# Attention row sums: partial sums merged by accumulating DMA transfers, with input loads issued first and sums of squares on column groups

### What does this kernel compute?

```python
# _gn: group norm over 32 groups of 8 channels, no weights
# layer 0: 8 heads of 32 columns, 3136 tokens of one image attend to each other
qkv = einsum('bhwc,cd->bhwd', _gn(x), w_qkv)      # -> q, k, v, each (b, 8, 3136, 32)
attn = softmax(einsum('bnqd,bnkd->bnqk', q * 32**-0.25, k * 32**-0.25), axis=-1)
x = x + einsum('bhwc,cd->bhwd', einsum('bnqk,bnkd->bnqd', attn, v), w_proj)
# layer 1: attention along each row of the image, sigmoid in place of softmax
f, g, h = _gn(x) @ Wf + bf, _gn(x) @ Wg + bg, _gn(x) @ Wh + bh
x = x + einsum('bhij,bhjo->bhio', sigmoid(einsum('bhik,bhjk->bhij', f, g)), h)
```

### What does the change do?

In part b's fast form the two accumulators become `total` (three slots) and `other` (two). Once a unit is over, GpSimd issues two transfers from SBUF to SBUF that add to what is there: the unit's last tile onto `total`, then `other` onto `total`. The row sums of unit u - 2 are formed in unit u, at tile 2, by four matmuls in place of twelve, and their copy by ScalarE stands between the two exponentials of that tile; reciprocal and scaling move to tiles 9 and 17. The last unit forms those of the one before it later in the same unit. In part a the four sums of squares of a chunk are written to four column groups of one bank, with one maximum for the four. At the start the block that made the constants is gone: GpSimd makes them inside part a, TensorE waits for them, and SyncE issues the seven loads of the first image before the other semaphores are set and before the weights are loaded. In all three parts every engine sets its own semaphores. The exact form follows in the same places; it does not run with these inputs.

```diff
-        item_max = sb("item_max", [P, NQ])
+        chunk_max = sb("chunk_max", [P, NC])
...
-                for s in sems:
+                for s in x_loaded:
...
                 for c in range(NC):
                     load_x(0, c)
-                    if c == 0:
-                        sp.dma_start(w[:], w_qkv.rearrange("(h p) n -> p h n", p=P)).then_inc(w_loaded, 16)
+                for s in sems["SP"]:
+                    if s not in x_loaded:
+                        sp.sem_inc(s, START)
+                sp.dma_start(w[:], w_qkv.rearrange("(h p) n -> p h n", p=P)).then_inc(w_loaded, 16)
...
-                def head_norms(b, i):
-                    pe.wait_ge(squared, START + NQ * b + i + 1)
-                    pe.wait_ge(max_taken, START + NQ * b + i)
-                    nc.tensor.matmul(bank_n[:, 0:CW], k["head_sum_bf"][:], square[:, i % SR, :],
-                                     start=True, stop=True).then_inc(summed, 1)
+                def head_norms(b, c):
+                    pe.wait_ge(squared, START + NQ * b + 4 * (c + 1))
+                    pe.wait_ge(max_taken, START + NC * b + c)
+                    for j in range(4):
+                        last = nc.tensor.matmul(bank_n[j * HD:(j + 1) * HD, 0:CW], k["head_of_32_bf"][:],
+                                                square[:, (4 * c + j) % SR, :], start=True, stop=True)
+                    last.then_inc(summed, 1)
...
-                        if i >= 3:
-                            head_norms(b, i - 3)
+                        if i % 4 == 1 and i > 4:
+                            head_norms(b, i // 4 - 1)
...
+                pe.wait_ge(k["made"], IDENT_MADE)
                 for c in range(NC):
                     transposes(0, c)
+                pe.wait_ge(k["made"], AVERAGE_MADE)
                 gn.average_means(pe, 0)
                 gn.average_spread(pe, 0)
                 pe.wait_ge(w_split, START + 2)
+                pe.wait_ge(k["made"], HEADS_MADE)
...
+                make_consts(nc, k, pool)
...
-                def take_max(b, i):
-                    dve.wait_ge(summed, START + NQ * b + i + 1)
-                    v.reduce_max(item_max[:, i:i + 1], bank_n[:, 0:CW], AX.X).then_inc(max_taken, 1)
+                def take_max(b, c):
+                    dve.wait_ge(summed, START + NC * b + c + 1)
+                    v.reduce_max(chunk_max[:, c:c + 1], bank_n[:, 0:CW], AX.X).then_inc(max_taken, 1)
...
-    SUMS_AT = 3
-    INVERT_AT, SCALE_AT = 12, 20
+    SUMS_AT, INVERT_AT, SCALE_AT = 2, 9, 17
+    LATE_SUMS, LATE_INVERT, LATE_SCALE = 13, 19, NK - 1
...
-        part = sb("part", [P, 2, 2, HG, CW])
+        total = sb("total", [P, 3, HG, CW])
+        other = sb("other", [P, 2, HG, CW])
...
-                    if u:
-                        store_att(u - 1)
+                    if u > 1:
+                        store_att(u - 2)
...
+        def unit_at(u, kt, early, late):
+
+            if kt == early and u > 1:
+                return u - 2
+            return u - 1 if kt == late and u == UNITS - 1 else None
+
+        def merged_sums(pe, u, side):
+
+            pe.wait_ge(merged, 16 * (u + 1))
+            sum_ps = scores[:, 3 * side, 0:CW]
+            for h in range(HG):
+                last = nc.tensor.matmul(sum_ps[h * HD:(h + 1) * HD], k["ones"][:], total[:, u % 3, h, :],
+                                        start=True, stop=True)
+            last.then_inc(summed, 1)
+
+        def row_sums(pe, u, in_total, in_other, side, ring):
 
             pe.wait_ge(added, START + ADDS * (u + 2))
             pe.wait_ge(exps, START + 2 * NK * (u + 2))
             sum_ps = scores[:, 3 * side, 0:CW]
-            for a in range(2):
+            for a, kept in enumerate((total[:, in_total], other[:, in_other])):
...
-            out = part[:, slot, a]
+            out = other[:, in_other] if a else total[:, in_total]
...
-                            if u and kt == SUMS_AT + 1:
-                                pe.wait_ge(sum_copied, START + u)
+                            v = unit_at(u, kt - 1, SUMS_AT, LATE_SUMS)
+                            if v is not None:
+                                pe.wait_ge(sum_copied, START + v + 1)
                             score(n)
-                        if u < UNITS and u and kt == SUMS_AT:
+                        v = unit_at(u, kt, SUMS_AT, LATE_SUMS) if u < UNITS else None
+                        if v is not None:
                             pe.wait_ge(exps, START + 2 * (NK + n))
-                            row_sums(pe, u - 1, (u - 1) % 2, (n + 1) % 2, (NK * u - 1) % RING)
+                            merged_sums(pe, v, (n + 1) % 2)
...
                             if j == NK - 1:
-                                act.wait_ge(summed, START + 1 + v + 1)
+                                act.wait_ge(last_merged, 16 * (v + 1))
                             else:
                                 act.wait_ge(added, START + ADDS * (v + 1) + added_with(j))
                         exp(n, slice(SINGLE, SINGLE + 1), slice(0, 1))
+                        v = unit_at(u, kt, SUMS_AT, LATE_SUMS)
+                        if v is not None:
+                            if v:
+                                act.wait_ge(sums_stored, 16 * v)
+                            copy_sums(act, nc.scalar.copy, v, (n + 1) % 2)
                         exp(n, slice(3 * (n % 2), 3 * (n % 2) + 3), slice(1, HG))
                         if u and kt == LAG - 1:
                             copy_out(act, nc.scalar.copy, u - 1, (u - 1) % 2, (u - 1) // 2)
-                        if u and kt == SUMS_AT:
-                            if u > 1:
-                                act.wait_ge(sums_stored, 16 * (u - 1))
-                            copy_sums(act, nc.scalar.copy, u - 1, (n + 1) % 2)
...
-                            add_probs(dve, u, u % 2, kt, lambda j: (NK * u + j) % RING)
-                            if u and kt == INVERT_AT:
-                                dve.wait_ge(sums_loaded, 16 * u)
+                            if kt == 1 and u > 2:
+                                dve.wait_ge(summed, START + 1 + u - 2)
+                            if kt == 3 and u > 1:
+                                dve.wait_ge(merged, 16 * (u - 1))
+                            add_probs(dve, u, u % 3, u % 2, kt, lambda j: (NK * u + j) % RING)
+                            v = unit_at(u, kt, INVERT_AT, LATE_INVERT)
+                            if v is not None:
+                                dve.wait_ge(sums_loaded, 16 * (v + 1))
                                 nc.vector.reciprocal(inv_few[:], inv_few[:]).then_inc(inverted, 1)
-                            if u and kt == SCALE_AT:
-                                dve.wait_ge(inv_loaded, 16 * HG * u)
-                                scale_att(dve, u - 1, (u - 1) % 2)
+                            v = unit_at(u, kt, SCALE_AT, LATE_SCALE)
+                            if v is not None:
+                                dve.wait_ge(inv_loaded, 16 * HG * (v + 1))
+                                scale_att(dve, v, v % 2)
...
-                    for u in range(UNITS - 1):
-                        rows = sums[0:P:HD, :]
+                    def merge_last_tile(u):
+                        pool.wait_ge(exps, START + 2 * NK * (u + 2))
+                        pool.wait_ge(added, START + ADDS * (u + 1) + added_with(NK - 3))
+                        pool.dma_start(total[0:KLAST, u % 3], prob[0:KLAST, (NK * (u + 1) - 1) % RING], accum_op=ALU.add) \
+                            .then_inc(last_merged, 16)
+
+                    def merge_accumulators(u):
+                        pool.wait_ge(added, START + ADDS * (u + 2))
+                        pool.wait_ge(last_merged, 16 * (u + 1))
+                        if u:
+                            pool.wait_ge(merged, 16 * u)
+                        pool.dma_start(total[:, u % 3], other[:, u % 2], accum_op=ALU.add).then_inc(merged, 16)
+
+                    def fetch_sums(u):
                         pool.wait_ge(sum_copied, START + u + 1)
-                        pool.dma_start(d["sums"][u], rows).then_inc(sums_stored, 16)
+                        pool.dma_start(d["sums"][u], sums[0:P:HD, :]).then_inc(sums_stored, 16)
                         pool.wait_ge(sums_stored, 16 * (u + 1))
                         pool.dma_start(inv_few[:], d["sums"][u].rearrange("h t -> (h t)").rearrange("(p n) -> p n", p=P)) \
                             .then_inc(sums_loaded, 16)
+
+                    def spread_inverse(u):
                         pool.wait_ge(inverted, START + u + 1)
                         pool.dma_start(d["inv"][u].rearrange("h t -> (h t)").rearrange("(p n) -> p n", p=P), inv_few[:]) \
                             .then_inc(inv_stored, 16)
...
                         for h in range(HG):
                             pool.dma_start(inv[h * HD:(h + 1) * HD, :], d["inv"][u, h:h + 1].broadcast_to([HD, CW])) \
```

(122 more changed lines are left out.)

75 lines of the change are left out of this document (35 added, 40 removed).

### What does the profiler show before the change?

One profiled execution on the slowest core, in us unless ns is written; L12 is line 12 of the kernel. 1 busy time (PEld: TensorE's weight loads), 2 busy tenths in 40 slices (PEclk: granted clock), 3 DMA queues, 4 the chain that ended last, 5 costly groups with the idle time before them and its releaser, 6 DMA issues. The chain is left out here.

```text
span 3248.3 us, 78672 instructions
## 1 busy us (share of the span) xinstructions
PE 3099.2 (95%) x32842; PEld 1470.3 (45%) x32842; DVE 2894.9 (89%) x2167; ACT 2744.3 (84%) x3450; POOL 306.1 (9%) x475
## 2 busy tenths in 40 slices
PE   6998999999999999999999999999999999968998
PEld 5887333333333333333333333333333333337777
DVE  6886899999999999999999999999999999977665
ACT  4554899999999999999999999999999999954443
POOL 2112000000000000000000000000000000000011
PEclk9999999999999999999999999999999999989999
DMA  7886300020012002100200020002000000023332
GB/s 256 302 301 263 138 25 25 19 82 22 25 32 69 23 24 62 47 16 22 84 26 16 25 82 25 25 16 82 25 25 18 23 22 25 19 89 109 119 119 63
DMA packets 130968, 226.22 MB, mean 70 GB/s; under 512 B 16852, under 2 KB 113552, under 8 KB 129616
## 3 DMA queue, kind: packets, MB, share of 16 engines
q1 hardware_dynamic: 118320, 207.68, 18.9%
q0 software_dynamic: 12320, 13.83, 1.9%
HBM read 117.64 MB, written 103.81 MB: 68 GB/s over the span
## 5 line engine op out<-in xcount | busy, mean ns | idle before, releaser
L904 ACT ACTIVATE b_prob<-b_scores 128x448 f32<-128x448 f32 (+1 forms) x2800 | 2386.6, 918 | 86.5 <-PE b_scores L747 86.5
L794 DVE TENSOR_TENSOR b_part<-b_part,b_prob 128x1792 f32<-128x1792 f32 x1120 | 2183.0, 2014 | 117.5 <-ACT b_prob L904 111.8
L757 PE MATMUL b_out<-b_prob,b_v_st 128*32 128x448 f32 x11200 | 1343.3, 551 | 35.6 <-ACT b_att L800 35.4
L747 PE MATMUL b_scores<-b_q_st,b_k_st 32*128 32x448 f32 x16800 | 1235.4, 395 | 11.6 <-DMA b_k_st<-k_scratch 10.1
L747 PEld LDWEIGHTS b_scores<-b_q_st,b_k_st 32*128 32x128 f32 x16800 | 693.4, 183 | 1053.7 <-ACT b_prob L904 921.0
L757 PEld LDWEIGHTS b_out<-b_prob,b_v_st 128*32 128x32 f32 x11200 | 230.6, 108 | 472.1 <-issue 411.6
L790 DVE TENSOR_TENSOR b_part<-b_prob 128x1792 f32<-128x1792 f32 x112 | 224.6, 2021 | 16.6 <-ACT b_prob L904 16.6
L1009 POOL DMA_DIRECT2D sums_scratch<-b_sums x55 | 32.4, 590 | 1179.8 <-ACT b_sums L805 1179.8
L1014 POOL DMA_DIRECT2D inv_scratch<-b_inv_few x55 | 30.2, 549 | 963.1 <-DVE b_inv_few L956 942.2
L1019 POOL DMA_DIRECT2D b_inv<-inv_scratch x220 | 109.2, 502 | 92.0 <-DMA inv_scratch<-b_inv_few 84.8
L1285 ACT COPY c_y_nat<-c_bank 112x512 f32<-112x512 f32 x56 | 30.4, 589 | 92.7 <-PE c_bank L1189 92.7
(11 more groups left out here) (130 smaller groups left out, 2148.9 us busy)
## 6 DMA issues: line engine op xcount, KB each, us to landing
q_scratch<-a_parts SPq DMA_DIRECT2D x56, 448.0 KB, 7.8
k_scratch<-a_parts SPq DMA_DIRECT2D x56, 448.0 KB, 7.7
b_q_st<-q_scratch SPq DMA_DIRECT2D x56, 448.0 KB, 3.9
a_x_in<-in_x SPq DMA_DIRECT2D x28, 448.0 KB, 8.8
xT_scratch<-a_xT SPq DMA_DIRECT2D x4, 3136.0 KB, 10.4
att_scratch<-b_att SPq DMA_DIRECT2D x56, 224.0 KB, 2.0
c_att<-att_scratch SPq DMA_DIRECT2D x28, 448.0 KB, 5.2
c_yT<-xT_scratch SPq DMA_DIRECT2D x28, 448.0 KB, 5.7
```

The lines of the kernel that those rows point to most:

```text
L747: last = nc.tensor.matmul(scores[:, bank_of(side, h), 0:CW], k_st[g][ks][rows, cols], q_st[rows, slot, qs, :], start=n == 0, stop=n == len ...
L757: last = nc.tensor.matmul(out_ps[h * HD:(h + 1) * HD, 0:CW], v_st[g][:, kt, h * HD:(h + 1) * HD], prob[:, ring, h, :], start=kt == 0, stop ...
L794: nc.vector.tensor_tensor(out, out, prob[:, ring(kt)], ALU.add).then_inc(added, 1)
L904: nc.scalar.activation(prob[0:m, n % RING, to, :], scores[0:m, of, 0:CW], ACT.Exp, bias=-SHIFT) \
```

### How long did it take before?

| | before |
|---|---|
| median of three runs | 3250.56 us |
| profiled execution, its own time | 3251.02 us |
| its span in the profile | 3248.3 us |
| PE busy | 3099.2 us (95%) |
| DVE busy | 2894.9 us (89%) |
| ACT busy | 2744.3 us (84%) |
| POOL busy | 306.1 us (9%) |

### Did it help?

The edit saved 4.2% of the run time.

The kernel takes 3114.16 us after the change (median of four runs, 3111.64 to 3114.79) against 3251.97 us before, a ratio of 0.9575 with a 95% interval of 0.9558 to 0.9591: 137.8 us less. The profiled execution has a span of 3113.1 us, where it was 3248.3 us.

What follows compares the result with a forecast made beforehand. The prediction took ScalarE and VectorE together to set part b's unit, with TensorE mostly waiting for exponentials. Gains of 77 + 14 + 8 + 1 = 100 us gave 3150 us, with a range of 3112 to 3195 us.

Steps and rivals of the forecast that it cites:

- What bounds the kernel: Part b: ScalarE and VectorE together set the unit; TensorE, though it looks busiest, mostly waits for exponentials.
- How much is left of the hole: Part b, at the row sums: a hole of 0.7 us stays where there were 2.1, gaining 77 us over 55 units.
- The ceiling: Part b: VectorE's additions stay, so the hole is all that can be gained, 117.5 us at most.
- Part a: Sums of squares, 40.5 us of TensorE: a quarter to a half left on four column groups, gaining 14 us.
- The start: First load, issued at 9.44 us behind constants and semaphores, would be issued at some 2 us, gaining 8 us.
- The 1 us for the starts of the other parts: Starts of the parts: may give 1 us more.
- The rival: Part b: last tile's accumulating transfer lands after ScalarE wants its ring place; at 15 us, about 3315 us; slower given 0.09.

### Why was the prediction right, and which of its terms were mis-sized?

The cause of the measured gain is one hole in ScalarE's and VectorE's work that opened once a unit in the attention part (part b), at the row sums, and that the change nearly closed. A unit is one image, four heads and 448 query tokens, and has 25 tiles of 128 keys. The attention part took 2560.76 us before and 2448.65 us after, 112.1 of the 135.2 us between the two profiled spans, and the kernel before with the attention part's change alone ran in 3141.3 us against 3253.2 us, 111.9 us less.

- **What bounds the kernel.** The prediction said that ScalarE and VectorE set the unit, and that TensorE, busiest by the profile, mostly waits for exponentials. That ScalarE and VectorE set it held. VectorE's idle time before its additions fell from 117.5 to 5.9 us, and the period of a unit from 45.53 to 43.49 us, with the same additions and the same exponentials. Both are busy for 99% of the attention part now, 95% before. TensorE's busy share there is as high, 98% before and 99% after, and a round of twelve matmuls would cost a kernel bound by TensorE about as much; what tells the two apart is that TensorE's weight loads wait. Between 1000 and 1500 us those of the scores waited this long for exponentials (us in total, times, longest us), before and after:

```profile
PEld b_scores L747 <- ACT b_prob L904: 181.5, 248, 0.7
```

```profile
PEld b_scores L780 <- ACT b_prob L957: 190.8, 259, 2.1
```

  Of 500 us that is over a third; "mostly" is more than these lines show.

- **How much is left of the hole.** The prediction expected 0.7 us to stay of 2.1 us, so 77 us gained. This is the term that was mis-sized: 0.26 us stayed of 2.11 us, and 112 us were gained. Its 0.7 us had no working: by its numbers the first exponential of the tile covers 0.2 us of some 0.9 us of matmuls. And of ScalarE's waits it named two, 0.80 us before the copy of the sums and 0.98 us behind it; the 0.33 us that were missing to the 2.1 us, ahead of tile 3, it did not account for. The matmuls did shrink to 0.96 us a unit, but they begin while ScalarE is still copying the previous unit's output, so that this copy covers part of them and the exponential a larger part, as the timeline of TensorE and ScalarE after the change shows:

```profile
1486.98 0.54 ACT L845 COPY b_att<-b_out 128x448 f32<-128x448 f32 x1
1487.15 0.16 PEld L809 LDWEIGHTS b_scores<-b_total,ones 128*32 128x32 f32 x8 [0.50 <-ACT b_prob L957]
1487.15 0.96 PE L809 MATMUL b_scores<-b_total,ones 128*32 128x448 f32 x8
1487.39 0.58 ACT L957 ACTIVATE b_prob<-b_scores 128x448 f32<-128x448 f32 x1
...
1488.81 0.88 PE L780 MATMUL b_scores<-b_q_st,b_k_st 32*128 32x448 f32 x12
```

  The matmuls begin 0.24 us before the first exponential, and the next tile's scores, which wait for the sums' copy, run under the second exponential. Before, with the sums at tile 3, TensorE waited for the output's copy at tile 2, 0.64 us a unit and 35.4 us in all, and tile 3's scores came late by it; now the row sums' matmuls run in that place and it waits 0.6 us in the whole run.

- **The cause has three pieces, and the prediction gave the number of matmuls nearly all the credit.** With twelve row-sum matmuls in place of four, all else as changed, the kernel took 3192.8 us, 78.6 us more. The sums' copy back behind both exponentials, with four matmuls, took 3157.6 us, 43.5 us more. The sums back at tile 3 took 3139.8 us, 25.6 us more. All three at once, with the transfers still in place, took 3220.3 us, 106.2 us more, and ScalarE's hole was back at 0.33, 0.74 and 0.98 us. So the number of matmuls is the largest piece, and the place of the copy and the tile are pieces of their own; the three overlap, and the single costs do not add up.

- **The ceiling.** The prediction held that the hole is all that can be gained in the attention part, 117.5 us at most. 112.1 us came.

- **Part a.** For the sums of squares of q and k, written to four column groups of one bank, 14 us were forecast, and 11.7 us came between part a's first product and the attention part. The sums of squares fell from 40.5 to 10.4 us of TensorE's time, but TensorE's busy time in the stretch fell by only 9.4 us, to 255.90 of 279.32 us, as their matmuls had overlapped with others. VectorE's maxima over them fell too, from 69.8 to 17.3 us, as one now serves four. Which of the two gave the 11.7 us was not tried, so the cause here is argued and not shown. The Trainium skill ("TensorE: Matmul & The Clock Gate", section "Why this matters for your kernels") says that matmuls with few output columns run at the same time when each writes its own group of 32 output partitions. The trace agrees: each still takes 362 ns, as before, and the 112 of them are busy for a quarter of the time. A small loss stands against the gain. The first 16 products of part a begin 0.37 us apart, and those behind them 0.20 us, with a granted clock of 0.50 (1.2 GHz) from 28 to 30 us and 1.00 (2.4 GHz) from 35 us on; between 20 and 28 us TensorE had been busy for 0.59 us. Before, only the first 9 began 0.37 us apart, though the profile gives a clock of 1.00 there; 7 times 0.17 us makes the loss some 1.2 us, an estimate from these starts.

- **The start.** 8 us were forecast for the earlier first load, and 11.5 us came. The load is issued 8.2 us earlier (9.44 to 1.24 us), and the first transposes begin 8.3 us earlier (13.70 to 5.36 us). From there to the first product it takes 22.70 us in place of 25.84 us: the weights' load no longer stands between the loads of the first and the second chunk of the image, and TensorE's wait of 2.13 us for the second chunk is gone. The prediction had left this out. No run had the start alone, so that the order of the loads is the reason of those 2.13 us is argued from the timelines. The 1 us for the starts of the other parts did not show: the end of the program took 357.07 us, 356.97 us before.

- **The rival.** The prediction named one way to a longer time: the transfer that adds a unit's last tile lands only after ScalarE needs that place of the ring of probabilities, about 12 us into the next unit; at 15 us it would have cost 165 us. It landed 6.6 us after its issue in the median, and ScalarE waited for it 2.8 us in the whole run.

The terms 112, 12 and 11.5 us add up to 135 us, where 77, 14, 8 and 1 made 100 us. The direction and the main mechanism were right, and the remainder of the hole was set too large. The measured 3114.16 us lie 36 us under the forecast of 3150 us and only 2 us above the lower end of the stated range.

### What carries over to other kernels?

Where two engines run without a gap and a third looks busiest, look for the one place per iteration where the two stand still, and count it by the idle columns of their own rows; here that sum, 117.5 us, was the ceiling, and 112.1 us of it came. A small product that another engine must copy out does least harm when it starts under one piece of that engine's work and its copy stands ahead of another, so that little is seen of the wait for it and of the wait on it; here place and order were worth tens of microseconds beside the number of matmuls. Work that is merged outside the engines, and read an iteration later, cost next to nothing here, as it landed in that slack: ScalarE waited for it 2.8 us in the whole run.

### What did the runs show of the hardware?

Two accumulating transfers a unit, SBUF to SBUF and issued by GpSimd, land as follows by the page of the changed kernel (number, size each, median us from issue to landing):

```profile
b_total<-b_other POOLq DMA_DIRECT2D x55, 896.0 KB, 7.0
...
b_total<-b_prob POOLq DMA_DIRECT2D x55, 448.0 KB, 6.6
```

Twice the bytes took 0.4 us longer. The Trainium skill ("DMA: Bandwidth & Descriptors", section "Anatomy of one DMA — SWDGE (gpsimd) path") fits a transfer issued by GpSimd by 2.0 us and 436 thousand bytes for each further us. By that page the estimates are 3.1 and 4.1 us; the measured 6.6 and 7.0 us are some 3 us longer, and the measurement decides. Whether the addition or the other transfers underway make the difference was not tried.

What came behind them took longer, off the path. The store of the row sums, which GpSimd issues 0.66 us after one of these transfers in the timeline at 1489 us, landed 6.1 us after its issue in the median, in place of 1.7 us before the change. The later it is issued behind that transfer, the sooner it lands: with the copy of the sums behind both exponentials it is issued 1.59 us behind it and lands in 5.2 us, with the sums at tile 3 2.79 us behind it and in 3.9 us, and with all three edits 4.78 us behind it and in 3.0 us. That is what a store would do that waits for the transfer ahead of it. GpSimd's wait for the stored sums grew from 109.8 to 320.7 us over the run, while VectorE's scaling waited only 1.4 us for the inverses. And with the DMA engines' share in the attention part up from 0.12 to 0.32, VectorE's additions on the same memory took 2018 ns in the mean in place of 2014 ns.
